# Vocabulary layer norm spread over VectorE and ScalarE, with a rearranged last stage

## What was changed

- The row sums of the vocabulary norm leave GpSimd, where they were trees of additions, for one reduction each on VectorE. Subtracting the mean and scaling by the reciprocal deviation leave GpSimd for 35 calls each on ScalarE, one for each row of a partition.
- The plan gets entries for the two sums at 17.0 and 33.0, the reciprocal moves from 42.0 to 38.5, and `BEAT0` goes from 75 to 68.
- In the last stage the gain is applied and the scores are summed before the deviation is known. The deviation and a precomputed sum of the shifts are applied to the four scores. The next index copy is issued earlier, ScalarE scales two of the four experts instead of one, the token row is added before the last two experts, and the loads of expert outputs wait for the group's output instead of its index copy.

```diff
         gate_p = sb("gate_p", [P, 3, HE])
+        beta_sum = sb("beta_sum", [P, EX])
...
         vsq = big[:, 4608:4608 + (VB + 1) * D].rearrange("p (j f) -> p j f", f=D)
-        vtree = big[:, 6912:6912 + (VB + 1) * D // 2].rearrange("p (j f) -> p j f", f=D // 2)
         y_ring = big[:, :].rearrange("p (s k f) -> p s k f", s=2, k=16)
...
         vocab_mid = sem("vocab_mid")
+        vocab_zero = sem("vocab_zero")
+        vocab_summed = sem("vocab_summed")
+        vocab_centred = sem("vocab_centred")
         vocab_sq = sem("vocab_sq")
...
-        TAIL = 28
+        TAIL = 27
...
                 plan.append((t - 0.1, "top turn", bit // 13 ^ 1))
-        plan.append((42.0, "vocabulary", 0))
-        BEAT0 = 75.0
+        plan += [(17.0, "vocabulary sum", 0), (33.0, "vocabulary squares", 0), (38.5, "vocabulary", 0)]
+        BEAT0 = 68.0
         BEAT = (t - 75.0 - BEAT0) / (PAIRS + 1)
...
-                    sp.wait_ge(tidx_ready, i * 2 + (s + 1))
+                    sp.wait_ge(out_ready, i * 2 + (s + 1))
                     sp.dma_start(y_ring[:, s, :, :],
...
             zeroed = Chain(pool, vocab_chain)
-
-            def sum_rows(of, to):
-                zeroed.step(pool.tensor_tensor(vtree, of[:, :, 0:D // 2], of[:, :, D // 2:D], ALU.add))
-                for d in (16, 8, 4, 2):
-                    zeroed.step(pool.tensor_tensor(vtree[:, :, 0:d], vtree[:, :, 0:d], vtree[:, :, d:2 * d], ALU.add))
-                return pool.tensor_tensor(to, vtree[:, :, 0], vtree[:, :, 1], ALU.add)
-
-            pool.wait_ge(vocab_in, 16)
-            pool.wait_ge(vocab_rest, 16)
-            zeroed.step(pool.memset(vrow[0:1, 0, 0:D], 0.0))
-            zeroed.step(sum_rows(vrow[:, :, 0:D], vsum[:, 0, :]))
-            zeroed.step(pool.tensor_scalar(vsum[:, 1, :], vsum[:, 0, :], -1.0 / D, None, ALU.mult))
-            pool.tensor_tensor(vrow[:, :, D:2 * D], vrow[:, :, 0:D],
-                               vsum[:, 1, :].unsqueeze(2).broadcast_to([P, VB + 1, D]), ALU.add).then_inc(vocab_mid, 1)
             zeroed.mark(pool.memset(ident_f[:, :], 0.0))
...
                                pattern=[[-1, P]], channel_multiplier=1).then_inc(consts, 1)
-            pool.wait_ge(vocab_sq, 1)
-            sum_rows(vsq, vsum[:, 2, :]).then_inc(vocab_var, 1)
+            pool.wait_ge(vocab_in, 16)
+            pool.memset(vrow[0:1, 0, 0:D], 0.0).then_inc(vocab_zero, 1)
...
-            pool.wait_ge(vocab_rstd, 1)
-            pool.tensor_tensor(vrow[:, :, D:2 * D], vrow[:, :, D:2 * D],
-                               vsum[:, 3, :].unsqueeze(2).broadcast_to([P, VB + 1, D]), ALU.mult).then_inc(vocab_done, 1)
             pool.memset(self_low[:, :], -BIG).then_inc(low_filled, 1)
...
             act.wait_ge(vocab_mid, 1)
+            for n in range(VB + 1):
+                m = act.activation(vrow[:, n, D:2 * D], vrow[:, n, 0:D], ACT.Identity, bias=vsum[:, 1, n:n + 1])
+            m.then_inc(vocab_centred, 1)
+            act.wait_ge(vocab_centred, 1)
             act.activation(vsq[:, :, :], vrow[:, :, D:2 * D], ACT.Square).then_inc(vocab_sq, 1)
...
             act.activation(vsum[:, 3, :], vsum[:, 2, :], ACT.Sqrt, bias=eps[:, 0:1], scale=1.0 / D).then_inc(vocab_std, 1)
+            act.wait_ge(vocab_rstd, 1)
+            for n in range(VB + 1):
+                m = act.activation(vrow[:, n, D:2 * D], vrow[:, n, D:2 * D], ACT.Copy, scale=vsum[:, 3, n:n + 1])
+            m.then_inc(vocab_done, 1)
...
                     act.wait_ge(y_loaded[s], i * 16 + 16)
-                    for k in range(TB):
-                        m = act.activation(gated[:, k, EX - 1, :], y_ring[:, s, k, (EX - 1) * D:EX * D], ACT.Copy,
-                                           scale=gate[:, k, EX - 1:EX])
+                    for e in range(EX - 2, EX):
+                        for k in range(TB):
+                            m = act.activation(gated[:, k, e, :], y_ring[:, s, k, e * D:(e + 1) * D], ACT.Copy,
+                                               scale=gate[:, k, e:e + 1])
                     m.then_inc(last_gated, 1)
-                    act.wait_ge(out_ready, i * 2 + (s + 1))
+                    act.wait_ge(out_ready, i * 2 + (s + 3))
                     act.dma_start(out_v[:, bass.ds(i * (2 * TB) + s * TB, TB), :], o_ring[:, s, :, :]
...
                     merge()
+                if what == "vocabulary sum":
+                    dve.wait_ge(vocab_zero, 1)
+                    dve.wait_ge(vocab_rest, 16)
+                    V.tensor_reduce(vsum[:, 0, :], vrow[:, :, 0:D], AX.X, ALU.add).then_inc(vocab_summed, 1)
+                    dve.wait_ge(vocab_summed, 1)
+                    V.tensor_scalar(vsum[:, 1, :], vsum[:, 0, :], -1.0 / D, None, ALU.mult).then_inc(vocab_mid, 1)
+                if what == "vocabulary squares":
+                    dve.wait_ge(vocab_sq, 1)
+                    V.tensor_reduce(vsum[:, 2, :], vsq, AX.X, ALU.add).then_inc(vocab_var, 1)
                 if what == "vocabulary":
...
             pre.mark(V.memset(endT[:, NB:NB + 32], 0))
+            dve.wait_ge(ffn_in, 16 * 3)
+            pre.mark(V.tensor_reduce(beta_sum[:, :], gate_p[:, 2, :].rearrange("p (h e) -> p e h", h=HD), AX.X, ALU.add))
...
                 V.tensor_copy(tidx[:, s, :], endT[:, s * TB:(s + 1) * TB]).then_inc(tidx_ready, 1)
+            dve.sem_inc(out_ready, 2)
             tail = Chain(dve, dve_tail)
...
                                             den[:, :, :].unsqueeze(3).broadcast_to([P, TB, HD, EX]), ALU.mult))
+                    V.tensor_copy(tidx[:, s, :], endT[:, bass.ds(i * (2 * TB) + (2 + s) * TB, TB)]).then_inc(tidx_ready, 1)
+
                     ag = agg[:, :, :, :].rearrange("p k h e -> p k (h e)")
...
                     over_f = lambda v: v.unsqueeze(2).broadcast_to([P, TB, HE])
+                    over_e = lambda v: v.unsqueeze(2).broadcast_to([P, TB, EX])
                     tail.step(V.tensor_tensor(ag, ag, over_k(gate_p[:, 0, :]), ALU.add))
...
                                     ).then_inc(tail_var, 1)
+                    tail.step(V.tensor_tensor(ag, ag, over_k(gate_p[:, 1, :]), ALU.mult))
+                    tail.step(V.tensor_reduce(sc4[:, :, :], agg[:, :, :, :].rearrange("p k h e -> p k e h"), AX.X, ALU.add))
                     dve.wait_ge(tail_std, i * 2 + (s + 1))
                     tail.step(V.reciprocal(red[:, 4, :], red[:, 3, :]))
-                    tail.step(V.tensor_tensor(ag, ag, over_f(red[:, 4, :]), ALU.mult))
-                    tail.step(V.tensor_tensor(ag, ag, over_k(gate_p[:, 1, :]), ALU.mult))
-                    tail.step(V.tensor_tensor(ag, ag, over_k(gate_p[:, 2, :]), ALU.add))
-
-                    tail.step(V.tensor_reduce(sc4[:, :, :], agg[:, :, :, :].rearrange("p k h e -> p k e h"), AX.X, ALU.add))
+                    tail.step(V.tensor_tensor(sc4[:, :, :], sc4[:, :, :], over_e(red[:, 4, :]), ALU.mult))
+                    tail.step(V.tensor_tensor(sc4[:, :, :], sc4[:, :, :],
+                                              beta_sum[:, :].unsqueeze(1).broadcast_to([P, TB, EX]), ALU.add))
...
                     tail.step(V.tensor_tensor(agg[:, :, :, :], other, own, ALU.is_gt))
-                    V.tensor_tensor(sc4[:, :, :], sc4[:, :, :], red[:, 5, :].unsqueeze(2).broadcast_to([P, TB, EX]),
+                    V.tensor_tensor(sc4[:, :, :], sc4[:, :, :], over_e(red[:, 5, :]),
                                     ALU.subtract).then_inc(tail_sub, 1)
...
                     tail.step(V.reciprocal(red[:, 1, :], red[:, 0, :]))
-                    V.tensor_tensor(gate[:, :, :], gate[:, :, :],
-                                    red[:, 1, :].unsqueeze(2).broadcast_to([P, TB, EX]), ALU.mult
-                                    ).then_inc(gate_ready, 1)
+                    V.tensor_tensor(gate[:, :, :], gate[:, :, :], over_e(red[:, 1, :]), ALU.mult).then_inc(gate_ready, 1)
                     dve.wait_ge(gate_ready, i * 2 + (s + 1))
...
                     dve.wait_ge(y_loaded[s], i * 16 + 16)
-                    for e in range(EX - 1):
+                    for e in range(EX - 2):
                         tail.mark(V.tensor_tensor(gated[:, :, e, :], y_ring[:, s, :, e * D:(e + 1) * D],
                                                 gate[:, :, e:e + 1].broadcast_to([P, TB, D]), ALU.mult))
-                    dve.wait_ge(dve_tail, tail.at + (tail.base + tail.n - 1))
+                    dve.wait_ge(dve_tail, tail.at + (tail.base + tail.n))
                     dve.wait_ge(out_stored[s], i * 16 + 16)
-                    tail.mark(V.tensor_tensor(o_half[:, 0, :, :], gated[:, :, 0, :], gated[:, :, 1, :], ALU.add))
-                    dve.wait_ge(dve_tail, tail.at + (tail.base + tail.n - 1))
+                    tail.step(V.tensor_tensor(o_half[:, 0, :, :], gated[:, :, 0, :], gated[:, :, 1, :], ALU.add))
+                    tail.step(V.tensor_tensor(o_half[:, 0, :, :], o_half[:, 0, :, :],
```

(7 more changed lines are left out.)

## The program it belongs to

```python
# D = 64, 16384 tokens, vocabulary of 4360 rows, 4 heads x 4 experts
h = take(W.T, x); h[x == 0] = 0                         # token rows
n = layernorm(h)                                        # no gain, eps 1e-5
h = h + sigmoid(n @ q @ n.T) @ n                        # per sequence of 256 tokens
x = layernorm(h)
g = (x @ W_gat).reshape(M, 4, 4)                        # graph attention over 262144 edges + loops
e = leaky_relu(a_src[src] + a_dst[dst]); alpha = segment_softmax(e, dst)
agg = segment_sum(g[src] * alpha, dst).reshape(M, 16) + b_gat
mu = agg.mean(-1); var = ((agg - mu) ** 2).mean(-1)
scores = ((agg - mu) * rsqrt(var + 1e-5) * gamma + beta).reshape(M, 4, 4).mean(1)
w, i = top_2(scores); w = softmax(w)                    # gate of each token
out = h + sum_e gate_e * (gelu(x @ W1[e] + b1[e]) @ W2[e] + b2[e])
```

## Baseline

| what | us |
|---|---|
| median of 3 runs | 2878.57 |
| lowest, highest | 2876.77, 2884.37 |
| profiled execution's own time | 2879.3 |
| span of the profiled execution | 2877.5 |
| VectorE busy over the span | 2371.2 (82%) |
| GpSimd busy over the span | 1893.6 (66%) |
| TensorE busy over the span | 2176.2 (76%) |
| ScalarE busy over the span | 874.9 (30%) |

### Profiler output for the unedited kernel

How to read it: one execution, slowest core, us unless ns; L and a number is a source line. 1 busy time by engine, 2 the same in 40 slices (tenths; PEclk the granted TensorE clock), 3 DMA queues, 4 the chain that set the end, 5 groups by cost and what they waited for, 6 DMA issues and landing times. The chain is left out here.

```text
span 2877.5 us, 52288 instructions
## 1 busy us (share of the span) xinstructions
PE 2176.2 (76%) x18833; PEld 1856.8 (65%) x18833; DVE 2371.2 (82%) x5863; ACT 874.9 (30%) x1557; POOL 1893.6 (66%) x1908
## 2 busy tenths in 40 slices
PE   0577776129999999999999989999999999997000
PEld 0356655128888877787777777777877787776000
DVE  9899999968888788878878887888788878877577
ACT  0355555133223222222322232223222222322222
POOL 6533331047777777777777777777777777776674
PEclk9977666559999999999999999999999999999555
DMA  2211110022222222222222222222222222221342
GB/s 78 68 28 24 28 28 13 32 59 52 54 52 64 49 52 57 57 49 52 60 53 52 53 60 50 52 57 57 50 52 57 57 49 52 60 54 38 106 135 76
DMA packets 186660, 156.69 MB, mean 54 GB/s; under 512 B 87696, under 2 KB 165440, under 8 KB 185056
## 3 DMA queue, kind: packets, MB, share of 16 engines
q1 hardware_dynamic: 109600, 113.32, 13.0%
q0 software_dynamic: 59488, 36.34, 8.4%
q10 hardware_dynamic: 17392, 4.35, 0.7%
HBM read 97.99 MB, written 55.87 MB: 53 GB/s over the span
## 5 line engine op out<-in xcount | busy, mean ns | idle before, releaser
L696 POOL DMA_INDIRECT key_b<-node_table,src_i x1600 | 1556.9, 973 | 487.9 <-issue 487.9
L813 PE MATMUL ps_sort<-piece,work 128*128 128x256 bf16 x12288 | 1410.1, 273 | 14.9 <-DVE work L1232 14.9
L813 PEld LDWEIGHTS ps_sort<-piece,work 128*128 128x128 bf16 x12288 | 1190.6, 99 | 190.9 <-issue 57.5
L976 ACT ACTIVATE ex<-expo 128x136 f32<-128x136 f32 x128 | 40.5, 316 | 1315.8 <-DVE expo L1309 1315.8
L1329 DVE TENSOR_TENSOR shared<-iota,shared 128x1024 bf16<-128x1024 bf16 x512 | 320.8, 684 | 0.0
L674 POOL DMA_INDIRECT shared<-vocabulary_rows,ids x128 | 152.5, 1191 | 237.3 <-DVE X L1149 185.8
L1232 DVE TENSOR_SCALAR work<-near_code 128x640 bf16<-128x640 bf16 (+1 forms) x1024 | 248.1, 313 | 0.0
L1294 DVE SCALAR_TENSOR_TENSOR ad_in<-key_a,key_b 128x68 f32<-128x68 f32 (+1 forms) x128 | 36.3, 283 | 243.4 <-DMA key_b<-node_table,src_i 243.3
L864 PE MATMUL ps_front<-shared 128*128 128x128 bf16 x2048 | 140.9, 220 | 101.3 <-DVE shared L1329 101.2
L864 PEld LDWEIGHTS ps_front<-shared 128*128 128x128 bf16 x2048 | 119.4, 97 | 133.9 <-DVE shared L1329 133.7
L1247 DVE TENSOR_TENSOR shared<-ps_sort,low_mask 128x512 f32<-128x512 f32 x256 | 164.9, 686 | 48.4 <-PE ps_att L813 41.0
(11 more groups left out here) (258 smaller groups left out, 2574.3 us busy)
## 6 DMA issues: line engine op xcount, KB each, us to landing
slot_rows<-orow SPq DMA_DIRECT2D x128, 204.0 KB, 1.9
key_b<-node_table,src_i POOLq DMA_INDIRECT x1600
spare<-row_codes SPq DMA_DIRECT2D x64, 320.0 KB
spare<-row_codes SPq DMA_DIRECT2D x64, 256.0 KB
expert_rows<-y_out SPq DMA_DIRECT2D x64, 256.0 KB
big<-expert_rows SPq DMA_DIRECT2D x8, 2048.0 KB, 7.8
vocabulary_rows<-big SPq DMA_DIRECT2D x4, 1088.0 KB
result<-shared ACTq DMA_DIRECT2D x8, 512.0 KB, 5.8
```

What stands on the lines that cost most here:

```text
L696: pool.indirect_dma_start(grow[:, i % GROW, c, :], None, table, bass.IndirectOffsetOnAxis(ap=gidx[:, i * CH + c:i * CH + c + 1], axis=0)). ...
L813: m = pe.matmul(ps_own[s][:, c, :] if c < 4 else ps_fifth, onehot[s][:, l, c * P:(c + 1) * P], piece[:, k, l, :, :].rearrange("p f l -> p ...
```

## On the chip

The kernel needs nearly the same time, 0.39% less.

| kernel | median us | lowest to highest | runs |
|---|---|---|---|
| before | 2878.61 | 2875.3 to 2884.37 | 6 |
| changed | 2868.34 | 2862.41 to 2870.07 | 6 |

The ratio is 0.9961, 95% interval 0.9949 to 0.9973: faster by some 11 us (10.3 by the medians), outside the forecast range of 2873 to 2888. The profiled execution of the changed kernel took 2868.53 us, its span 2866.8.

A forecast was written before the change was run, and what follows sets the result against it. The prediction took the vocabulary row chain to bound the front and GpSimd's gathers the tail. Front +1.5 and tail +1.5 us made +3, rounded down to +2 for freer gathers: 2880.5 us, range 2873 to 2888.

The forecast's parts named there:

- the pace of GpSimd's gathers in the last stage: Last 205 us: groups of gathers set the pace, about 22 us each against some 18.5 us of VectorE work.
- the front: First 120 us, sort on VectorE beside the vocabulary layer norm: forecast a net +1.5 us.
- 1 us "freer": Last stage: gathers may run a little freer, for which the sum of +3 us was rounded down to +2.
- the chain of vocabulary rows: Front: row sum done at 23, centring 35, squares 43, reciprocal 49, scaling 57.5; first attention value at 101.4 us.
- The wait: Front: VectorE's wait for the first attention value, 8.60 us before, forecast to become 19 us.
- The three exchanges moved behind the value: Front: the plan puts three exchanges fewer ahead of the first attention value; done afterwards, they cost 7.2 us.
- Freed contention on VectorE: First 62 us: exchanges stretched beside GpSimd's tensor work lose an estimated 14 us, which turn into waiting.
- The two row sums: Front, VectorE: two added sums of 2,240 elements, 2.4 us each, 5 us together.
- ScalarE scaled the 35 rows: Front: scaling 35 rows on ScalarE at 0.245 us each, done at 57.5 us.
- the centring: Front: centring of 35 rows on ScalarE, from the row sum at 23 to 35 us.
- The work after the last rows: End of tail: VectorE waits for ScalarE's 32 calls (7.9 us), then adds twice; about +1.5 us.
- The earlier index copy: Tail: brings nothing, since GpSimd's groups of gathers set the pace.

## Review

### Why the prediction was wrong

The forecast was 2880.5 us, 2 us slower; the kernel became about 10 us faster. Two steps failed: the pace of GpSimd's gathers in the last stage, and the size of what the front gains. In the profiled executions of the two kernels they are of a size (6.4 and 6.1 us less); the first is the surer, as one small edit to the products moves it by itself.

**The gathers of the last stage were taken as a fixed pace.** The forecast held that GpSimd's gathers set the pace of that stage, which is right, and that the change would at most make them 1 us "freer". That is where the main cause lay. A gather that starts just after VectorE has begun a product of 1,024 elements takes up to 1.99 us instead of 0.94. In the kernel before, the third of three products in a row starts 0.07 us ahead of a gather in every group but the last, and that gather takes 1.96 or 1.97 us. The change gives the third product to ScalarE, and the busy time of the 128 gathers falls from 134.9 to 128.5 us, the stage from first to last gather from 178.5 to 172.1. Of nine gathers over 1.5 us two remain, which start just after the first product of their group. Two runs show the cause. With the third product back on VectorE and all else changed, the gathers were busy 134.2 us again. And the kernel before, with only a short pause put between its three products, fell to 128.4 and became 6.1 us faster (ratio 0.9978, 0.9969 to 0.9988); its third product starts 0.17 us behind that gather, which then takes 0.96 us. The rearranged stage alone was 13.4 and 9.0 us faster in two comparisons; in both traces of it a pause of GpSimd in the last group, whose cause isn't known, was also 4.3 us shorter.

The rows that gave this away stood in the trace of the kernel before: a gather of 1.96 or 1.97 us beside the products in seven of the eight groups, on the engine that sets the pace. Their mean of 1,054 ns against 945 for an undisturbed one makes 14 us over 128 gathers, and the forecast did not ask what made them long.

The Trainium skill, in "SBUF — State Buffer", section "SBUF: two separate sides", says that VectorE and GpSimd share a port pair under an exclusive lock, and that whoever starts first gets the pair for its whole instruction. It counts among the holders VectorE operations in a two-port mode, and, against a GpSimd operation that reads SBUF, those with two SBUF inputs. For the two-port mode it describes that GpSimd can't write the descriptors of a DMA that it issues meanwhile. The traces agree for a gather that comes second: each of the 41 gathers over 1.5 us started inside a product with two inputs and ended 0.81 to 0.82 us after that product's end. They don't agree the other way round. Two products that start with a gather in flight took 2.40 us together, against 2.36, and weren't held to the end of the gather's 0.94. The traces don't show the lock itself.

**The front was mis-sized, its mechanism was right.** The forecast said that the first attention value hangs on the chain of vocabulary rows (sum, centring, squares, reciprocal, scaling, store), that the VectorE time freed from contention turns into waiting for it, and that the net is +1.5 us: 7.2 us of exchanges moved behind the value, less 5.7 by which it comes earlier. The wait did grow, from 8.60 to 16.2 us (forecast 19). With the reciprocal put two exchanges later and the same work on VectorE, the value came 4.0 us later. But the value came at 96.28 instead of the forecast 101.4, so its shift was 10.8 us and not 5.7:

- The stores of the rows began 8.3 us earlier, not 5.7. The first row sum was done at 21.7 and not 23, as the exchange ahead of it shrank: its two halves took 1.32 + 1.30 us once GpSimd's additions beside them were gone, where they had taken 4.68 + 2.13. The reciprocal was done at 46.4, not 49, and the stores started at 54.98, not 57.5.
- The first gathers were not expected to change. From the first gather to the first transpose it was 7.0 us instead of 9.3: VectorE stood waiting and made no exchanges beside them after 80.1, and three of the first four took 0.94 or 0.95 us, where three of four had taken 1.84 to 2.03. It looks like the contention of the last stage again: with the attention put back to 75 in the plan, exchanges ran beside them, three of the first four took 1.66 to 1.97 us and the value came at 97.8.
- The three exchanges moved behind the value cost 7.1 us, as forecast (7.2), but the small waits after it were about 2.4 us shorter, for which the forecast had no term.

That makes -6.1 us in the two traces (-10.8 + 7.1 - 2.4) instead of +1.5. How much of it is lasting is less sure: the vocabulary part alone was 5.4 us faster (ratio 0.9979, 0.9969 to 0.9988), and in one set the whole change was 7.6 us faster than its last stage alone, while the ends of the sort differ by 2.4 us on average over four traces each, which themselves spread over 6 us.

**What was right.** Freed contention on VectorE was forecast at 14 us. It reached the wait 18.4 us earlier; less the 7.1 of moved exchanges and plus the 5.0 of new sums that is an estimate of 16. The two row sums cost 2.47 and 2.48 us (forecast 2.4 each). ScalarE scaled the 35 rows in 8.47 us (forecast 8.6); the centring took 8.47 too, where 12 were allowed for, but VectorE's order, not the centring, set when the squares were summed. The work after the last rows became 1.3 us longer (forecast 1.5), as ScalarE's 32 calls take 7.74 us and VectorE waits 2.84 for them. The earlier index copy brought nothing to the gathers. Moving BEAT0 to 68 brought nothing either: back at 75 the wait was 11.0 us and the kernel took 2859.55 us, beside 2860.5 for the change.

### What to carry to other kernels

When GpSimd's gathers set the pace, compare the mean of one with its shortest, and look at what VectorE does beside each long one: a gather that starts just after a large two-input operation there waits for its end, which can cost as much again as the gather takes alone (1.97 against 0.94 us here). A small shift is enough, so compare the two start times. A pause that puts the operation behind the gather frees that gather, and so does one of the operations handed to ScalarE, even where VectorE gets no faster. And freed VectorE time is worth only as much as the transfer chain it waits for moves: look for the first long wait behind the change, and price the chain that ends it.

### What the runs showed that was not expected

- The contention goes both ways. GpSimd's additions stretch VectorE's exchanges (6.03 us for a pair beside one addition of 4.79, against 2.36), and VectorE's products stretch GpSimd's gathers (1.97 against 0.94 us).
- Products and additions of 1,024 elements act alike, and only the start times differ. In the kernel before, the gathers beside the additions that follow the products took 0.94 to 0.97 us: two start up to 0.04 us ahead of an addition, the other two in the last 0.15 us of one. In the changed kernel one gather in each group starts inside the first of the last two additions and is held up by 0.3 us. It ends at 2707.94, again 0.82 us after that addition's end at 2707.12. The timeline of the changed kernel:

```profile
2705.89 1.23 DVE L1475 TENSOR_TENSOR shared<-shared 128x1024 f32<-128x1024 f32 x1 [2.82 <-ACT shared L1013]
2706.69 1.25 POOL L703 DMA_INDIRECT spare<-slot_rows,tidx  x1 [0.30 <-issue]
2707.15 1.22 DVE L1476 TENSOR_TENSOR shared<-shared 128x1024 f32<-128x1024 f32 x1
```

- A wait on VectorE repaid a part of itself: from the first gather of the rows that VectorE was waiting for to the first transpose it took 2.3 us less.
- Executions of the same front ended the sort anywhere from 583.3 to 589.4 us, with the first attention value within 0.3 us of each other. So a difference of less than about 6 us in a stage as long as this one can't be judged from one trace.
